# Quantised weights prepared in the first attention and kept in DRAM; the quantised feed-forward batch by batch inside the last group of the second

## The edit

Eight units of 128 weight rows are loaded, quantised and transposed during items 10 to 38 of the first attention, and their bf16 transposes and row steps are written to two DRAM tensors; they are read back after the attention's last weights. The feed-forward of batch b is spread over the items that follow item 56 + b: variance and centring one item later, the first linear layer two items later, gelu three, the second linear layer four. Batches 6 and 7, and the second layers of batches 4 and 5, are done after the last item. The rounding is split between ScalarE and VectorE: ScalarE scales and adds the magic constant, VectorE clamps, ScalarE subtracts the constant and writes bf16.

```diff
...
+wT_kept = nc.dram_tensor("quantised_weights", [P, 2, KT, D], BF16).ap()
+step_kept = nc.dram_tensor("weight_steps", [UNITS_Q * P], F32).ap()
+UNIT_ITEM = [10 + 8 * (n // 2) + 2 * (n % 2) for n in range(UNITS_Q)]
...
+    def load_units(first):
+        if first == 0:
+            sp.wait_ge(a1_xT, B)
+        for n in (first, first + 1):
+            wait(sp, s_hq, n - 1)
+            t = n % KT
+            sp.dma_start(unit_rows[n % 2], T["w3" if n >= KT else "w1"][t * P:(t + 1) * P, :]).then_inc(s_wn, 16)
+    def keep_units(first):
+        for n in (first, first + 1):
+            sp.wait_ge(s_hTc, n + 1)
+            t = n % KT
+            sp.dma_start(wT_kept[:, n // KT, :, t * P:(t + 1) * P],
+                         unit_T16[n % 2].rearrange("p (k n) -> p k n", k=KT)).then_inc(s_wst, 16)
...
+        if 3 <= g < 7:
+            keep_units(2 * g - 6)
+        if 2 <= g < 6:
+            load_units(2 * g - 4)
+    sp.wait_ge(s_qs, UNITS_Q)
+    sp.dma_start(step_kept.rearrange("(n p) -> p n", p=P), unit_step, allow_slow_non_contiguous=True).then_inc(s_wst, 16)
...
+    sp.wait_ge(s_wst, 16 * (UNITS_Q + 1))
+    sp.dma_start(wT16.rearrange("p w t n -> p (w t n)"),
+                 wT_kept.rearrange("p w t n -> p (w t n)")).then_inc(s_fi, 16)
+    sp.dma_start(wrow.rearrange("p w n -> p (w n)"), step_kept.partition_broadcast(P)).then_inc(s_fi, 16)
     sp.wait_ge(a2_wol, GH * G)
-    for w, name in enumerate(("w1", "w3")):
-        sp.dma_start(wnat[w], T[name].rearrange("(t p) n -> p t n", p=P)).then_inc(s_fi, 16)
+    for w, (bias, ln) in enumerate((("b1", "gamma"), ("b3", "beta"))):
+        sp.dma_start(lnrow[:, w, :], T[ln].partition_broadcast(P)).then_inc(s_fi, 16)
+        sp.dma_start(brow[:, w, :], T[bias].partition_broadcast(P)).then_inc(s_fi, 16)
...
+ORDER = [(0, 0), (1, 0)]
+for _b in range(2, B - 2):
+    ORDER += [(_b - 2, 1), (_b, 0)]
+ORDER += [(4, 1), (6, 0), (5, 1), (7, 0), (6, 1), (7, 1)]
+NTH = {bw: n + UNITS_Q for n, bw in enumerate(ORDER)}
...
+        if i - 2 in UNIT_ITEM:
+            turn_unit(UNIT_ITEM.index(i - 2))
...
+    def turn_unit(n):
+        pe.wait_ge(s_hq, n + 1)
+        wait(pe, s_hTc, n)
+        for k in range(KT):
+            mm = pe.transpose(hbank(7)[:, k * P:(k + 1) * P], unit_q16[n % 2][:, k * P:(k + 1) * P], identb[:])
+        mm.then_inc(s_hT, 1)
...
+            if h == 0 and i > LAST + 2:
+                pe.wait_ge(s_dr, i - LAST - 2)
+            if h == 1 and i > LAST + 2:
+                pe.wait_ge(s_hTc, NTH[i - LAST - 3, 0] + 1)
+                wait(pe, s_ev, i - LAST - 4)
...
             turn_k(i + 1)
         turn_probs(i, 3)
         turn_probs(i, 4)
+        b = i - LAST
+        if b >= 4:
+            turn_hidden(b - 4, 1, i)
         if more:
             project_q(i + 2, (1, 2, 3) if new_weights else (3,))
+        if b >= 2:
+            turn_hidden(b - 2, 0, i)
         weigh(i, 2)
+        if b >= 2:
+            linear(b - 2, 0, 0, i)
+        if b >= 4:
+            linear(b - 4, 1, 2, i)
         weigh(i, 3)
         weigh(i, 4)
+    def turn_hidden(b, w, i=None, bk=3):
+        n = NTH[b, w]
+        pe.wait_ge(s_hq, n + 1)
+        if i is not None and i + 1 < ITEMS:
+            pe.wait_ge(a2_kcl, i + 2)
+        else:
+            pe.wait_ge(a2_max, 4 * ITEMS)
+        if i is None:
+            pe.wait_ge(s_hTc, n)
+            if b == B - 1 and w == 0:
+                pe.wait_ge(a2_acc, ITEMS)
+            elif b == B - 1:
+                pe.wait_ge(s_dr, B - 1)
+        for k in range(KT):
+            mm = pe.transpose(hbank(bk, w)[:, k * P:(k + 1) * P], h16[w][:, k * P:(k + 1) * P], identb[:])
+        mm.then_inc(s_hT, 1)
+    def linear(b, w, bk, i=None):
+        pe.wait_ge(s_hTc, NTH[b, w] + 1)
+        pe.wait_ge(s_fi, 16 * 6)
+        if i is not None and w == 0:
+            pe.wait_ge(a2_acc, i)
+        elif i is not None and i + 1 < ITEMS:
+            pe.wait_ge(a2_kTl, i + 2)
+        for k in range(KT):
+            mm = pe.matmul(bank(bk), hT16[w][:, k * P:(k + 1) * P], wT16[:, w, k, :],
+                           start=(k == 0), stop=(k == KT - 1))
+        mm.then_inc(s_lin[w], 1)
+    def quantised_end():
+        project_out(ITEMS - 1)
+        turn_hidden(4, 1)
+        linear(4, 1, 2)
+        turn_hidden(6, 0, bk=1)
+        linear(6, 0, 7)
+        turn_hidden(5, 1)
+        linear(5, 1, 4)
+        turn_hidden(7, 0, bk=1)
+        linear(7, 0, 0)
+        turn_hidden(6, 1)
+        linear(6, 1, 5)
+        turn_hidden(7, 1)
+        linear(7, 1, 7)
     ffn_out, last_conv = pe_layer0(pe, turn_gated, project_q_head, project_kv1, turn_k1)
     for i in range(ITEMS):
         step1(i)
     for i in range(ITEMS):
         step(i)
-    project_out(ITEMS - 1)
+    quantised_end()
...
+        if i in UNIT_ITEM:
+            unit_steps(UNIT_ITEM.index(i))
+        if i - 1 in UNIT_ITEM:
+            quantise_unit(UNIT_ITEM.index(i - 1))
...
+    def row_steps(step, inv, rows):
+        ch.link(dve.tensor_reduce(step, rows, AX, ALU.max, apply_absolute_value=True))
+        ch.link(dve.tensor_scalar(step, step, 1.0 / 127.0, 1e-8, ALU.mult, ALU.max))
+        dve.reciprocal(inv, step).then_inc(s_qs, 1)
+    def quantise(n, dst, rows, inv):
+        dve.wait_ge(s_qs, n + 1)
+        ch.link(dve.tensor_scalar(rows, rows, inv, MAGIC, ALU.mult, ALU.add))
+        ch.link(dve.tensor_scalar(rows, rows, MAGIC + 127.0, MAGIC - 127.0, ALU.min, ALU.max))
+        dve.tensor_scalar(dst, rows, MAGIC, None, ALU.subtract).then_inc(s_hq, 1)
+    def unit_steps(n):
+        dve.wait_ge(s_wn, 32 * (n // 2 + 1))
+        row_steps(unit_step[:, n:n + 1], unit_inv[:, n:n + 1], unit_rows[n % 2])
+    def quantise_unit(n):
+        if n == 0:
+            dve.wait_ge(s_rope, 1)
+        wait(dve, s_hT, n - 1)
+        quantise(n, unit_q16[n % 2], unit_rows[n % 2], unit_inv[:, n:n + 1])
...
+        if q >= 4:
+            hidden_steps(q - 4, 1)
...
+        if q >= 2:
+            hidden_steps(q - 2, 0)
...
+        if q >= 4:
+            clamp(q - 4, 1)
...
+        if q >= 2:
+            clamp(q - 2, 0)
+        if q >= 1:
+            variance(q - 1)
...
+        if q >= 5:
+            add_hidden(q - 5)
...
+        if q >= 1:
+            centre(q - 1)
+        if q >= 2:
+            dequantise1(q - 2, 0)
...
+    def variance(b):
+        if b == 0:
+            dve.wait_ge(a2_kv, LAST + 2)
+            ch.mark(dve.memset(magic[:, 0:1], MAGIC))
+            ch.mark(dve.memset(magic[:, 1:2], -MAGIC))
+        dve.wait_ge(a2_acc, LAST + b + 1)
+        ch.link(dve.bn_stats(stats[:, b, :], acc2[:, b, :]))
+        ch.link(dve.bn_aggr(mv[:, b, :], stats[:, b, :]))
+        dve.tensor_scalar(qvar[:, b:b + 1], mv[:, b, 1:2], EPS_LN, None, ALU.add).then_inc(s_var, 1)
+    def hidden_steps(b, w):
+        n = NTH[b, w] - UNITS_Q
+        if w == 0 and b < B - 1:
+            dve.wait_ge(s_ln, b + 1)
+        elif w == 1:
+            dve.wait_ge(s_gelu, b + 1)
+        row_steps(qstep[:, n:n + 1], qinv[:, n:n + 1], acc2[:, b, :])
+    def clamp(b, w):
+        dve.wait_ge(s_qa, NTH[b, w] - UNITS_Q + 1)
+        dve.tensor_scalar(acc2[:, b, :], acc2[:, b, :], MAGIC + 127.0, MAGIC - 127.0, ALU.min,
+                          ALU.max).then_inc(s_qc, 1)
+    def quantise_hidden(b, w):
+        n = NTH[b, w] - UNITS_Q
+        dve.wait_ge(s_hT, NTH[b - 1, w] + 1)
+        dve.wait_ge(s_hq, NTH[b, w])
+        quantise(NTH[b, w], h16[w], acc2[:, b, :], qinv[:, n:n + 1])
+    def dequantise1(b, bk):
+        n = NTH[b, 0] - UNITS_Q
+        dve.wait_ge(s_lin[0], b + 1)
+        dve.wait_ge(s_fi, 16 * 6)
+        dve.scalar_tensor_tensor(out=acc2[:, b, :], in0=bank(bk), scalar=qstep[:, n:n + 1], in1=wrow[:, 0, :],
+                                 op0=ALU.mult, op1=ALU.mult).then_inc(s_dr, 1)
+        if b >= 6:
+            dve.wait_ge(s_dr, b + 1)
+            dve.tensor_tensor(acc2[:, b, :], acc2[:, b, :], brow[:, 0, :], ALU.add).then_inc(s_act, 1)
+    def centre(b):
+        dve.wait_ge(s_root, b + 1)
+        return dve.tensor_scalar(acc2[:, b, :], acc2[:, b, :], mv[:, b, 0:1], qrstd[:, b:b + 1], ALU.subtract,
+                                 ALU.mult).then_inc(s_ctr, 1)
+    def dequantise2(b, bk):
+        n = NTH[b, 1] - UNITS_Q
+        dve.wait_ge(s_lin[1], b + 1)
+        ch.link(dve.scalar_tensor_tensor(out=acc2[:, b, :], in0=bank(bk), scalar=qstep[:, n:n + 1],
+                                         in1=wrow[:, 1, :], op0=ALU.mult, op1=ALU.mult))
+        ch.link(dve.tensor_tensor(acc2[:, b, :], acc2[:, b, :], brow[:, 1, :], ALU.add))
+        dve.tensor_tensor(x_res[:, b, :], acc2[:, b, :], x_res[:, b, :], ALU.add).then_inc(s_fin, 1)
+    def add_hidden(b):
+        dve.wait_ge(s_dq, b + 1)
+        dve.tensor_tensor(x_res[:, b, :], acc2[:, b, :], x_res[:, b, :], ALU.add).then_inc(s_fin, 1)
+    def normalise_last(b):
+        rows = acc2[:, b, :]
+        centre(b)
+        dve.wait_ge(s_ctr, b + 1)
```

(216 more changed lines are left out.)

91 lines of the change are left out of this document (2 added, 89 removed).

## The computation

```python
def _fake_quant_lastdim(x):
    s = jnp.max(jnp.abs(x), axis=-1, keepdims=True) / 127.0
    s = jnp.maximum(s, 1e-08)
    return jnp.clip(jnp.round(x / s), -127.0, 127.0) * s

def _dyn_quant_linear(x, w, b):
    return jnp.einsum('bti,oi->bto', _fake_quant_lastdim(x), _fake_quant_lastdim(w)) + b

def _L1_ffn_ref(h, gamma, beta, w1, b1, w3, b3):
    h = _layernorm(h, gamma, beta)
    h = _dyn_quant_linear(h, w1, b1)
    h = jax.nn.gelu(h, approximate=False)
    return _dyn_quant_linear(h, w3, b3)

x = x + _L0_attn_ref(_L0_cond_ref(x, ...), ...)
x = x + _L0_ffn_ref(_L0_cond2_ref(x, ...), ...)
x = x + _L1_attn_ref(_L1_cond_ref(x, ...), w_qkv, w_o)
x = x + _L1_ffn_ref(_L1_cond2_ref(x, Wq, Wk, Wv, Wo, ..., k_cache, v_cache, ...), gamma, beta, w1, b1, w3, b3)
```

## The kernel as it stood

| | |
|---|---|
| time, median of 3 runs | 2221.28 us (2221.23 to 2223.15) |
| the profiled execution: its own time | 2225.66 us |
| the profiled execution: span in the trace | 2223.6 us |
| PE busy | 2057.3 us, 93% |
| DVE busy | 1564.7 us, 70% |
| ACT busy | 1304.6 us, 59% |
| POOL busy | 793.9 us, 36% |
| chain that ended last, by engine | PE 84%, DVE 10%, ACT 3% |

### Profiler output for the unedited kernel

One profiled execution on the slowest core, in us unless ns is written; L12 is line 12 of the kernel. 1 busy time (PEld: TensorE's weight loads), 2 busy tenths in 40 slices (PEclk: granted clock), 3 DMA queues, 4 the chain that ended last, 5 costly groups with the idle time before them and its releaser, 6 DMA issues.

```text
span 2223.6 us, 35355 instructions
## 1 busy us (share of the span) xinstructions
PE 2057.3 (93%) x12261; PEld 1723.7 (78%) x12280; DVE 1564.7 (70%) x3415; ACT 1304.6 (59%) x3765; POOL 793.9 (36%) x779
## 2 busy tenths in 40 slices
PE   6999977999999999989999999999999999999744
PEld 5777656888888888778888888888888888888621
DVE  5566743555555555568878888878788888888787
ACT  3566653544544444456777777767677676777421
POOL 4100004100000000046656666666666666566231
PEclk9999998999999999999999999999999999999955
DMA  8011101001100110121111211111111111121100
GB/s 282 24 49 44 49 1 67 30 23 44 48 29 20 48 48 2 51 71 32 59 50 30 77 33 58 51 32 58 48 57 52 31 59 52 29 67 32 32 10 29
DMA packets 39361, 106.02 MB, mean 48 GB/s; under 512 B 10242, under 2 KB 15618, under 8 KB 34834
## 3 DMA queue, kind: packets, MB, share of 16 engines
q1 hardware_dynamic: 22802, 70.17, 9.0%
q0 software_dynamic: 16384, 33.59, 5.3%
HBM read 101.63 MB, written 2.10 MB: 47 GB/s over the span
## 4 chain that ended last, share of the span: by engine, by line
PE 84%; DVE 10%; ACT 3%; issue 1%; DMA 0%; POOL 0%; SPq 0%; DVEq 0%; ACTq 0%; POOLq 0%
PE PS L1433 9%; PE PS L1445 8%; PE PS L1342 8%; PE PS L1213 7%; PE PS L1273 7%; PE PS L1400 7%; PE PS L1418 6%; PE PS L1356 4%; PE PS L1226 4%; PE PS L1403 3%; PE PS L344 3%; PE PS L1258 2%; PE PS L1241 2%; PE PS L334 2%; PE PS L488 1%
## 5 line engine op out<-in xcount | busy, mean ns | idle before, releaser
L2010 POOL DMA_INDIRECT kcache<-in_kcache,rows x256 | 252.2, 985 | 562.1 <-DVE x_res L1526 491.3
L1662 DVE CUSTOM_DVE_ANT_0 pr<-PS,ffn_weights,sm 128x640 f32<-128x640 f32 x256 | 225.4, 885 | 134.3 <-PE PS L1403 134.3
L2018 POOL DMA_INDIRECT vcache<-in_vcache,rows x256 | 259.4, 1013 | 138.3 <-PE PS L1241 62.7
L1930 ACT ACTIVATE pr<-pr,sm 128x640 f32<-128x640 f32 x256 | 212.8, 831 | 43.7 <-DVE sm L1662 43.7
L1678 DVE TENSOR_TENSOR prT_lo<-PS,prT_hi 128x512 fp32r<-128x512 f32 x320 | 209.6, 686 | 39.7 <-ACT prT_hi L1941 39.1
L1941 ACT ACTIVATE prT_hi<-PS 128x512 fp32r<-128x512 f32 x320 | 178.4, 596 | 67.5 <-PE PS L1418 58.9
L2024 POOL TENSOR_TENSOR vcached_lo<-vcache,vcached_hi 128x512 fp32r<-128x512 f32 x64 | 83.2, 1300 | 276.3 <-ACT vcached_hi L1913 276.3
L1418 PE MATMUL PS<-consts,pr 128*128 128x128 f32 x1280 | 173.6, 273 | 6.9 <-DVE prT_lo L1678 4.6
L1418 PEld LDWEIGHTS PS<-consts,pr 128*128 128x128 f32 x1280 | 150.2, 141 | 32.0 <-DVE prT_lo L1678 6.3
L1803 ACT ACTIVATE pr<-pr,sm 128x128 f32<-128x128 f32 x256 | 99.7, 391 | 105.3 <-DVE sm L1516 103.3
L1400 PE MATMUL PS<-kT_lo,qT_hi 128*128 128x320 f32 x512 | 154.0, 309 | 0.0
(11 more groups left out here) (309 smaller groups left out, 6277.0 us busy)
## 6 DMA issues: line engine op xcount, KB each, us to landing
arena<-in_wqkv SPq DMA_DIRECT2D x16, 1536.0 KB, 6.6
arena<-in_wo SPq DMA_DIRECT2D x16, 1024.0 KB, 5.7
arena<-in_wcT SPq DMA_DIRECT2D x8, 1024.0 KB, 5.8
kcache<-in_kcache,rows POOLq DMA_INDIRECT x256
vcache<-in_vcache,rows POOLq DMA_INDIRECT x256
arena<-in_xT SPq DMA_DIRECT2D x8, 256.0 KB, 6.8
x_res<-in_x SPq DMA_DIRECT2D x1, 2048.0 KB, 14.1
ffn_weights<-in_alibi SPq DMA_DIRECT2D x2, 1024.0 KB, 6.2
```

The costliest lines, as they stand in the source:

```text
L1662: dve.tensor_tensor_reduce(pr2[:, h, :].rearrange("p (a n) -> p a n", a=2), PS[:, SCORE_BANK[h]:SCORE_BANK[h] + 2, 0:HALF], keymask[:, b, ...
L1930: act.activation(pr2[:, h, :], pr2[:, h, :], ACT.Exp, bias=nm2[:, h:h + 1], scale=-1.0, accum_out=rs2[:, h:h + 1]).then_inc(a2_ex, 1)
L2010: pool.indirect_dma_start(out=kcache[:, c, :], out_offset=None, in_=T["kcache"], in_offset=bass.IndirectOffsetOnAxis(ap=rows[:, g, b, c:c ...
L2018: pool.indirect_dma_start(out=vcache[:, c, :], out_offset=None, in_=T["vcache"], in_offset=bass.IndirectOffsetOnAxis(ap=rows[:, g, b, c:c ...
```

## Measured

The edit saved 2.9% of the run time.

The kernel takes 2158.12 us (median of 4 runs, 2153.01 to 2160.79) against 2222.22 us before (median of 4, 2221.23 to 2225.21): ratio 0.9707, 95% interval 0.9686 to 0.9727. The forecast was 2164 us, range 2145 to 2188.

What follows compares the result with a forecast made beforehand. It took TensorE to pace the last group and VectorE to be busiest in the feed-forward tail. From 2221 us it took 86 freed, added 22 for stretched items and 6 for weight units: about 2163, predicted as 2164, range 2145 to 2188.

Steps and rivals of the forecast that it cites:

- freed 86 us of the tail: After the last output projection: of 120 us of feed-forward alone, 34 stay and 86 us are freed.
- a serial chain of 34 behind the last output projection: At the end, batch 7's steps from add to store, with batches 4 to 6 between on VectorE: 34 us.
- the last group give back 22 us: Last group: 3 to 5 us longer for each of four full items, 2 for half-filled ones, 22 in all.
- the 16.5 that were read: Last group before the change: TensorE sets the pace at about 16.5 us an item.
- 19 to 20 us an item: Full items of the last group: TensorE, VectorE and ScalarE each reach 19 to 20 us, with no slack left.
- the 6 that were put on it: A full item of the last group takes about 6 us more on VectorE.
- 6 us for the eight weight units: First attention: eight units add half a microsecond each to TensorE and some waits, 6 us.
- slower outcome, 2235 us: Last group: engines' fixed orders hold one another up, six items take 15 us longer each, about 2235 us; slower had chance 0.04.

## Review

### Why the prediction was right, and where it was not

The main cause of the measured 64 us (2222.2 to 2158.1) is that the feed-forward no longer runs by itself behind the attention. It took 123.5 us there from the last item's attention output on, with VectorE busy for 98 of them and TensorE for 50, and 33.1 us are left: 90.4 us. The two halves of the change were parted by a run: with the weights prepared early and the feed-forward still behind the last item, the kernel took 2209.4 us, its tail 106.0 us. So the early weights are worth 17.5 us of the tail and 12 us in all, and the move of the batches into the last group another 51.

Step by step:

- The prediction freed 86 us of the tail and left a serial chain of 34 behind the last output projection. The direction and the mechanism held; 90.4 us were freed, and 29.3 are left behind that projection. The chain could be priced because the old tail showed each of its passes by itself.
- It had the last group give back 22 us, 3 to 5 for each of four full items (with two linear layers in them) and 2 for the half-filled ones (with one). It was 21.7: 4.7, 4.5, 4.8 and 2.9 us for items 60 to 63, and 0.3, 2.0 and 2.5 for items 57 to 59. That the total fits is in part luck: an item before takes 17.2 us and not the 16.5 that were read, and 19 to 20 us on the fullest engine would make only 2.5 to 3.5 more than 16.5. The rest of the 3 to 5 came from no row; it met the 1.6 us by which a full item of 21.7 is longer than its fullest engine is busy (20.1).
- It put 19 to 20 us an item on each of TensorE, VectorE and ScalarE and so no slack on any. The trace has 20 us of TensorE, 18.5 of VectorE and 19 of ScalarE in a full item of 21.7; VectorE gained about 5 us and not the 6 that were put on it. This step failed in one point: it counted three engines, and there were four. GpSimd, with 17 us busy and another 0.3 us behind each issue of its eight gathers, was as full. Taking ScalarE's eight table loads out of the loop shortened items 60 to 63 by 0.9 us of 79.9; cutting TensorE's products of the feed-forward to a quarter, by 0.6; cutting VectorE's row maxima and clamps to an eighth of the columns, by 1.4; cutting GpSimd's passes to an eighth, by 0.1. With the first three together the items came to 76.6 us, up to 1.7 of them from a TensorE clock that fell to half in item 63 (an estimate); only with GpSimd's passes cut as well, at full clock, did they reach 70.9. Each of these is one execution: the 0.1 is no difference that such runs can tell, and how far the others scatter was not measured.
- It charged 6 us for the eight weight units. This term was mis-sized: it is 1.9 us. The 6 were half a microsecond on TensorE for each unit and 2 us of waits. Each unit moved the first attention by 0.24 us, and its own four bf16 transposes are 0.22 us each, overlapping, 0.4 us in all; TensorE stands idle before none of them, and VectorE had been busy for 146 of the 261 us of these items before.
- Its slower outcome, 2235 us, took 100 us for six items that take 15 longer, which make 90, and left the 6 us of the units out; by its own terms it is 2231. No item was stretched by more than 4.8 us.

The sum was 2163 us and the kernel took 2158: the tail gave 4 us more and the units cost 4 less, and the medians lie less far apart (64.1) than the profiled spans (67.7).

On ScalarE's loads, the Trainium skill's page "ScalarE: Activation LUTs", section "Table sets: the hidden batching unit", says that identity and copy are in every table set. The trace agrees: with Identity for the gelu of batches 0 to 3 and without the one-element exponential behind it, one load of 1.28 us is left in the last group where there were nine. The section "What ACT_TABLE_LOAD costs" of the same page of the Trainium skill puts a switch at about 2.66 us, the load and a drain of 1.38. Here the measurement decides: the pass before the load ends 0.02 us ahead of it and the gelu starts 0.02 us behind it, so a switch costs 1.3 us.

### What to carry to other kernels

A stage that runs on one engine behind a stage bound by another can be folded in item by item, and the gain is its length less what the items stretch: here 90 us against 22. Price the folded item on every engine, GpSimd and its gather issues included, before calling one of them the limit. Once several engines come within a few microseconds of the item, the chain of waits names only one of several equal paths: here lightening any one alone gave 0.1 to 1.4 us, and lightening all four gave far more than the sum of the parts (9.0 against 3.0).

### What the runs showed that was not expected

- GpSimd takes 1.3 us for a pass of two 128x512 float32 operands for which VectorE takes 0.69, and 0.32 us for one of 64 columns. The Trainium skill's "GPSIMD Engine Reference", section "Elementwise — side-by-side cycle accounting", gives a ratio of 1.96 for such an add at 2048 columns; 1.88 is measured here.
- Eight gathers an item hold GpSimd for about 10 us: most take 0.94 to 1.03 us (the longest 1.44), with 0.30 us between two of them.
- The thin end of the first attention (from item 59 to item 63, about 48 us) does not repeat from one execution to the next, and TensorE's granted clock goes with it: before it was 0.66 of full speed over 925 to 935 us, after 0.83, means between the levels of 1.2 and 2.4 GHz, with TensorE busy for 7.35 and 6.60 of these 10 us. With the feed-forward left at the end and the weights prepared early it was 0.83 over 915 to 925 us and 0.74 over 925 to 935. The windows, in that order (PEclk is the granted clock):

```profile
core 0: us, PE busy (x) PEld busy (x) DVE busy (x) ACT busy (x) POOL busy (x), PEclk, DMA share, GB/s
925.00:935.00 10.00, 7.35 (x33) 6.83 (x34) 5.04 (x9) 2.50 (x8) 0.00 (x0) 0.66 0.01 2
```

```profile
925.00:935.00 10.00, 6.60 (x37) 5.69 (x35) 6.75 (x12) 3.73 (x10) 0.00 (x0) 0.83 0.00 0
```

```profile
915.00:925.00 10.00, 8.33 (x44) 7.13 (x43) 4.60 (x10) 3.30 (x12) 0.00 (x0) 0.83 0.01 2
925.00:935.00 10.00, 6.60 (x29) 5.35 (x28) 6.29 (x12) 5.00 (x17) 0.00 (x0) 0.74 0.00 1
```

  Items 60 to 63 gained 1.2 us on the trace before in the second and lost 1.4 in the third. All ten profiled executions do the same work there, and its length follows the mean clock over it: 45.4 to 45.5 us at 0.91 (three executions), 46.9 at 0.86, 48.2 at 0.85, 48.1 at 0.83, 49.1 to 49.7 at 0.81 (four). No run set the clock, so that it is the cause is not shown.
- The longest wait at the very end is not what it seems: VectorE stands 3.56 us for GpSimd's pass on batch 6 with batch 7 behind it, but batch 7's linear layer ends only 0.3 us before that wait does, so another order could have won less than 1 us.
- Twice in the lightened kernels TensorE's granted clock fell to half for some 3.5 us inside an item of the last group, once after TensorE had been busy for 5.2 of 8.9 us and once after 4.2 of 6.2; a 128x512 float32 product took 0.63 us there and 0.40 before. The kernel after keeps full clock in all of these items.
